# Last two norms of a vision tower as one, with the expert routing split 8 and 24 tiles

### What does this kernel compute?

```python
h = _L0_tok_ref(...)                       # patches, two windowed blocks
h = concatenate([cls_tok, h], axis=1)
h = h + _L0_attn_ref(_layernorm(h), ...)   # four layers
h = h + _L0_ffn_ref(_layernorm(h), ...)    # experts, below

def _layernorm(x, eps=1e-5):               # the "final norm"
    return (x - mean(x)) / sqrt(var(x) + eps)

def _L0_ffn_ref(x, gamma, beta, Wr, br, W1, b1, W2, b2):
    EPS = 1e-05                            # the "expert norm": again a norm of x
    xn = (x - mu) * rsqrt(var + EPS) * gamma + beta
    logits = xn @ Wr + br                  # 8 experts
    top_vals, top_idx = top_k(logits, 2)
    w = softmax(top_vals)                  # two weights for each token
    w_full = sum over k of w[k] * one_hot(top_idx[k])
    for e in range(8):
        he = gelu(xn @ W1[e] + b1[e])      # 64 -> 128
        y = y + (he @ W2[e] + b2[e]) * w_full[..., e, None]
    return y
```

### What does the change do?

The two norms become one pass that writes the product of both scales: a root of the variance times (1 + EPS) plus EPS squared. Inside it TensorE makes the logits of the first 8 tiles (before the fifth variance product) and VectorE picks their experts ahead of its fourth multiply. The logits of the other 24 tiles are made behind the first and the second group of expert products, 12 in each; their picks stand ahead of weighting steps 4 and 5 and their weights are computed at step 8. The transposes are four of 8 tiles each, not five with some of 4; the last three come at groups 6, 7 and 8, and their stores stand in the transfer queue ahead of the spread transfers of mixes 16, 18 and 20. A Gelu on a scrap tile is put ahead of the experts' first function on ScalarE.

```diff
--- before.py
+++ after.py
@@ -123,8 +123,8 @@
         pe_w = sb("pe_w", [PIX, P])
         pe_v = sb("pe_v", [P, CV_N])
         pe_a = sb("pe_a", [P, P])
-        rows = sb("rows", [P, 3])
-        floor, live, eps = (rows[:, n:n + 1] for n in range(3))
+        rows = sb("rows", [P, 4])
+        floor, live, eps, eps_sq = (rows[:, n:n + 1] for n in range(4))
         top = sb("top", [P, 2])
         fold = sb("fold", [P, 2, 2, P])
         tw = sb("tw", [P, 2, TW_N])
@@ -196,7 +196,7 @@
         def layer_norm(block, it, width, source, parts, ones=True, ready=None, early=None, between=None, also=None,
                        plain=None, dve_squares=(2, 5), squares_given=False, act_given=(), variances_given=0, ahead=2,
-                       var_banks=(4, 5), preload=True):
+                       var_banks=(4, 5), preload=True, root=(1.0, None)):
@@ -251,7 +251,7 @@
                         if it or k >= RS:
                             act.wait_ge(s_xn, done(k - RS))
                         act.activation(rs[:, (it * CH + k) % RS, 0:width], banks[var_banks[k % NV]][:, 0:width],
-                                       ACT.Abs_reciprocal_sqrt, bias=eps).then_inc(s_rs, 1)
+                                       ACT.Abs_reciprocal_sqrt, scale=root[0], bias=root[1] or eps).then_inc(s_rs, 1)
             @block.vector
             def _(dve):
@@ -1466,6 +1466,7 @@
                              lv[:, it, LV["f1"]:LV["f1"] + 2], lv[:, it, LV["f2"]:LV["f2"] + 1], norms + 1,
                              after=h_added if it == LAYERS - 1 else None, shared=4)
+            norms = 6 + 2 * LAYERS
             lg = sbl("lg", [TT, NT, U])
             r1 = sbl("r1", [TT, NT, U])
             r2 = sbl("r2", [TT, NT, U])
@@ -1485,7 +1486,7 @@
             weight = KS[:, :].rearrange("p (n c) -> p n c", c=CW)
             ob = raw
-            TURNS = ((0, 0, 8), (4, 8, 12), (12, 12, 20), (20, 20, 28), (24, 28, 32))
+            TURNS = ((0, 0, 8), (8, 8, 16), (16, 16, 24), (24, 24, 32))
             s_wd = [sem(f"moe_weights_out_{n}") for n in range(len(TURNS))]
             s_wb = [sem(f"moe_weights_spread_{n}") for n in range(RING)]
             wd = nc.dram_tensor("moe_weights", (U, NT, TT), F32, kind="Internal").ap()
@@ -1493,16 +1494,18 @@
                 "logits", "step", "diff", "edge", "wt", "wtev", "up", "gelu", "gated", "down", "acc", "yt", "yev",
                 "out0", "out1")}
-            PARTS = (0, 12, NT)
+            PARTS = (0, 8, NT)
             STEPS = 17
             taken = [0]
-            def route_logits(pe, half):
-
-                for n in range(PARTS[half], PARTS[half + 1]):
+            def route_logits(pe, a, b):
+
+                pe.wait_ge(s_xn, norms * CH + b // TPC)
+                for n in range(a, b):
                     last = pe.matmul(banks[6][0:TT, n * U:(n + 1) * U], XN[:, n * TT:(n + 1) * TT],
                                      mw[:, MW["r"]:MW["r"] + U], start=True, stop=True)
-                last.then_inc(sm["logits"], 1)
+                if b in PARTS:
+                    last.then_inc(sm["logits"], 1)
             def then(dve, ins):
@@ -1627,7 +1630,7 @@
                 UNITS, MIXES = CH * U, CH * EXP
                 GROUPS, PER = MIXES // 2, EXP // 2
                 UP = (0, 1, 2, 3)
-                TURN_AT = {8: 2, 9: 3, 10: 4}
+                TURN_AT = {6: 1, 7: 2, 8: 3}
                 def finished(g):
@@ -1647,9 +1650,9 @@
                         k, u = divmod(i, U)
                         e, h = divmod(u, 2)
                         if u == 0:
-                            pe.wait_ge(s_xn, (7 + 2 * LAYERS) * CH + k + 1)
+                            pe.wait_ge(s_xn, norms * CH + k + 1)
                         if i == 2:
-                            pe.wait_ge(s_rs, 16 * CH)
+                            pe.wait_ge(s_rs, (norms + 1) * CH)
                         if h == 0 and i >= 4:
                             pe.wait_ge(sm["gelu"], i - 2)
                         r = slice(h * C, (h + 1) * C)
@@ -1670,9 +1673,8 @@
                     for g in range(GROUPS + PER):
                         if g in TURN_AT:
                             weights_turned(pe, TURN_AT[g])
-                        if g == 1:
-                            pe.wait_ge(s_xn, 16 * CH)
-                            route_logits(pe, 1)
+                        if g in (1, 2):
+                            route_logits(pe, *((PARTS[1], 20) if g == 1 else (20, NT)))
                         k = finished(g)
                         if k is not None:
                             pe.wait_ge(sm["acc"], (k + 1) * EXP)
@@ -1690,17 +1692,17 @@
                                 up(4 * g + u)
                         if g == 0:
                             weights_turned(pe, 0)
-                            weights_turned(pe, 1)
                         if behind:
                             down(2 * (g - 1))
                             down(2 * (g - 1) + 1)
                 @block.scalar
                 def _(act):
+                    act.activation(junk[:, :], junk[:, :], ACT.Gelu)
                     for g in range(GROUPS + PER):
                         if g == 0:
                             edge(act, 0)
-                        if g == 2 * PER - 2:
+                        if g == PER:
                             edge(act, 1)
                         if g in TURN_AT:
                             weights_stored(act, TURN_AT[g])
@@ -1724,18 +1726,17 @@
                                                bias=mv[:, MV["f1"] + e:MV["f1"] + e + 1]).then_inc(sm["gelu"], 1)
                         if g == 0:
                             weights_stored(act, 0)
-                            weights_stored(act, 1)
                 @block.vector
                 def _(dve):
                     weigh(dve, 0)
                     for m in range(MIXES):
                         k, e = divmod(m, EXP)
-                        if m == 3:
+                        if m == 4:
                             pick_first(dve, 1)
-                        if m == 6:
+                        if m == 5:
                             pick_second(dve, 1)
-                        if m == EXP + 4:
+                        if m == EXP:
                             weigh(dve, 1)
                         dve.wait_ge(s_wb[m % RING], 32 * (m // RING + 1))
                         dve.wait_ge(sm["down"], m + 1)
@@ -1760,9 +1761,8 @@
                 @block.sync
                 def _(sp):
-                    sp.wait_ge(s_var, 16 * CH)
+                    sp.wait_ge(s_var, (norms + 1) * CH)
                     weights_out(sp, 0)
-                    weights_out(sp, 1)
                     for m in range(MIXES + EXP + 2):
                         k, e = divmod(m - 2 * EXP - 4, EXP)
                         if e == 0 and 0 <= k < CH:
@@ -1770,8 +1770,8 @@
                             store(sp, k, 0)
                             if k < CH - 1:
                                 store(sp, k, 1)
-                        if 2 * EXP + 4 <= m < 2 * EXP + 2 + len(TURNS):
-                            weights_out(sp, m - 2 * EXP - 2)
+                        if m in (2 * EXP, 2 * EXP + 2, 2 * EXP + 4):
+                            weights_out(sp, m // 2 - EXP + 1)
                         if m < MIXES:
                             weights_spread(sp, m)
                     sp.wait_ge(sm["yev"], CH)
@@ -1780,19 +1780,14 @@
                         sp.wait_ge(sm[f"out{k}"], 16 * stores(CH - 2 + k))
-            norms = 6 + 2 * LAYERS
             normal = lambda k: XN[:, k * CW:(k + 1) * CW]
-
-            def normalised(e, k):
-                e.wait_ge(s_xn, norms * CH + k + 1)
             def first_part(pe, k):
                 if k == 4:
-                    pe.wait_ge(s_xn, (norms + 1) * CH + PARTS[1] // TPC)
-                    route_logits(pe, 0)
+                    route_logits(pe, 0, PARTS[1])
             def route_first_part(dve, k):
-                if k == CH - 3:
+                if k == 3:
                     pick_first(dve, 0)
                     pick_second(dve, 0)
@@ -1801,10 +1796,8 @@
             layer_norm(block, norms, CW, lambda k: ycols(k * CW, CW),
-                       lambda k, r: [(normal(k), ycols(k * CW, CW), r)], ready=summed, var_banks=(6, 7))
-            layer_norm(block, norms + 1, CW, normal, lambda k, r: [(normal(k), normal(k), r)],
-                       ready=normalised, early=route_first_part,
-                       between=first_part, var_banks=(2, 3, 4, 5), preload=False)
+                       lambda k, r: [(normal(k), ycols(k * CW, CW), r)], ready=summed, early=route_first_part,
+                       between=first_part, var_banks=(2, 3, 7), root=(1.0 + EPS, eps_sq))
             experts(block)
@@ -1842,8 +1835,8 @@
     one = np.ones((C, C), np.float32) / C
     one[0] = 0.0
     c["spread"] = diagonal(one)
-    rows = np.tile(np.array([[-MAX, 1.0, EPS]], np.float32), (C, 1))
```

(3 more changed lines are left out.)

### Where does the old version spend its time?

The page is one execution under the profiler, slowest core; times in us unless marked ns, Lnnn a source line. Parts: engine busy times, 40 slices in busy tenths (PEclk is TensorE's granted clock), DMA queues, the critical chain, the costliest instruction groups (busy, mean ns, idle before and its releaser), DMA issues.

```text
span 862.3 us, 22006 instructions; the slowest of 8 cores (857.3 to 862.3 us)
## 1 busy us (share of the span) xinstructions
PE 779.7 (90%) x8959; PEld 457.5 (53%) x8959; DVE 481.7 (56%) x819; ACT 563.0 (65%) x1092; POOL 281.1 (33%) x273
## 2 busy tenths in 40 slices
PE   6979999889899997998999899998989996989994
PEld 3546676533576764455744664485358434543442
DVE  4566666536566674266755582657266656353431
ACT  1566776578576765766777668677767776356662
POOL 4044555303345553030600240052006000255663
PEclk9979999989699998999999999999999998799997
DMA  4070000000000000000000000000000000546762
GB/s 94 5 201 20 17 20 14 3 0 2 18 16 19 20 11 1 1 26 27 1 1 1 2 1 1 0 2 1 1 1 1 1 1 1 112 105 127 147 152 49
DMA packets 31914, 26.29 MB, mean 30 GB/s; under 512 B 19829, under 2 KB 30453, under 8 KB 31654
## 3 DMA queue, kind: packets, MB, share of 16 engines
q1 hardware_dynamic: 31422, 24.78, 12.8%
q10 hardware_dynamic: 392, 0.09, 0.1%
HBM read 20.08 MB, written 1.81 MB: 25 GB/s over the span
## 4 chain that ended last, share of the span: by engine, by line
PE 72%; ACT 14%; DVE 6%; issue 4%; POOL 1%; DMA 0%; POOLq 0%; ACTq 0%; DVEq 0%; SPq 0%
PE psum L234 9%; PE psum L395 8%; PE psum L386 8%; PE psum L764 6%; PE psum L1656 5%; PE psum L1665 4%; PE psum L1230 3%; ACT probT L859 3%; PE psum L1241 3%; ACT prob L866 3%; PE psum L1144 2%; PE psum L1219 2%; PE psum L789 2%; PE psum L1361 2%; PE psum L713 2%
## 5 line engine op out<-in xcount | busy, mean ns | idle before, releaser
L943 POOL TENSOR_TENSOR ssb<-ssb,smax 128x784 f32<-128x784 f32 x64 | 96.1, 1502 | 113.3 <-DVE smax L918 113.0
L234 PE MATMUL psum<-KS,spread 128*128 128x396 f32 (+1 forms) x240 | 102.0, 552 | 8.0 <-ACT KS L247 2.8
L253 ACT ACTIVATE rs<-psum,rows 128x396 f32<-128x396 f32 (+1 forms) x128 | 74.5, 589 | 52.7 <-PE psum L234 49.0
L859 ACT ACTIVATE probT<-psum 128x392 f32<-128x392 f32 x128 | 57.2, 496 | 51.4 <-PE psum L764 51.1
L1723 ACT ACTIVATE hid<-psum,mv 128x396 f32<-128x396 f32 x128 | 65.2, 591 | 34.0 <-PE psum L1656 34.0
L1321 POOL TENSOR_TENSOR qs<-raw,qm 99x512 f32<-99x512 f32 x16 | 17.2, 1077 | 205.2 <-DVE qm L1291 205.2
L386 PE MATMUL psum<-XN,w1p 64*128 64x396 f32 (+1 forms) x384 | 75.8, 520 | 5.8 <-ACT hid L415 3.5
L1744 DVE SCALAR_TENSOR_TENSOR pos<-psum,mv,KS 128x396 f32<-128x396 f32 x64 | 39.9, 629 | 68.7 <-PE psum L1665 59.6
L415 ACT ACTIVATE hid<-psum,lv 128x396 f32<-128x396 f32 x128 | 63.3, 609 | 21.8 <-PE psum L386 21.7
L234 PEld LDWEIGHTS psum<-KS,spread 128*128 128x128 f32 x240 | 45.2, 206 | 59.2 <-issue 18.7
L764 PE MATMUL psum<-ident,prob 113*128 113x113 f32 x512 | 66.8, 276 | 8.5 <-issue 3.8
(11 more groups left out here) (215 smaller groups left out, 1511.0 us busy)
## 6 DMA issues: line engine op xcount, KB each, us to landing
KS<-moe_weights SPq DMA_DIRECT2D x128, 99.0 KB, 3.4
Y<-qk SPq DMA_DIRECT2D x224, 12.2 KB
lw<-in_lin_w SPq DMA_DIRECT2D x4, 512.0 KB, 10.3
pos<-in_positions SPq DMA_DIRECT2D x1, 1584.0 KB, 10.9
out<-raw SPq DMA_DIRECT2D x14, 99.0 KB
tw<-in_tok_w SPq DMA_DIRECT2D x2, 512.0 KB, 5.7
rel<-in_rpb_rev SPq DMA_DIRECT2D x49, 3.1 KB, 2.5
mw<-in_moe_w SPq DMA_DIRECT2D x1, 520.0 KB
```

The lines of the kernel that those rows point to most:

```text
L234: pe.matmul(banks[var_banks[k % NV]][:, 0:width], spread[:, :], square_of(k), start=True, stop=True).then_inc(s_var, 1)
L253: act.activation(rs[:, (it * CH + k) % RS, 0:width], banks[var_banks[k % NV]][:, 0:width], ACT.Abs_reciprocal_sqrt, bias=eps).then_inc(s_r ...
L859: act.activation(probT[:, g % 2, m, :, :].rearrange("p j (c n) -> p (j c) n", c=2), banks[4 + m].rearrange("p (x n) -> p x n", n=C)[:, :, ...
L943: pool.tensor_tensor(ssb[:, i % 3, :, :], ssb[:, i % 3, :, :], smax[:, i % 3, :].unsqueeze(2).broadcast_to([P, U, WIN]), ALU.subtract).the ...
```

### What were the times without the change?

| what | value |
|---|---|
| median of 3 runs | 864.27 us (863.45 to 865.09) |
| profiled execution, its own time | 864.11 us |
| span of its slowest core | 862.3 us (all cores 857.3 to 862.3) |
| PE / ScalarE / VectorE / GpSimd busy | 779.7 / 563.0 / 481.7 / 281.1 us |
| mean granted TensorE clock | 0.96 |
| first tile of the final norm to the first expert mix weighted | 706.9 to 743.4 us |
| last mix weighted | 849.5 us |

### Faster or slower?

Run time went down by 1.0%.

| | before | after |
|---|---|---|
| median of the runs (4 and 4) | 863.91 us | 855.8 us (854.34 to 857.02) |
| ratio to before | | 0.9899, 95% interval 0.9885 to 0.9912 |
| profiled execution, its own time | 864.11 us | 856.1 us |
| span of its slowest core | 862.3 us (core 0) | 854.1 us (core 6) |
| mean granted TensorE clock, by core | 0.958 to 0.963 | 0.957 to 0.975 |

The prediction was 856.2 us. The kernel is about 8 us or 1.0% faster.

A forecast was written before the change was run, and what follows sets the result against it. A serial chain was taken to bound the kernel from the last layer's end to the first weighted mix, and TensorE behind that. 11.4 us won, less 2 and 1.5 given back, made about 8 us less: 856.2 us, range 851.5 to 861.0.

The forecast's parts named there:

- The sum up to the first mixes: From the last layer's end to TensorE's end of the last 12 tiles' logits: about 732.5 instead of 743.9, 11.4 us less.
- TensorE, not the weights' transfer, would be the later of the two at the first mix: At the first mix: first weight there near 729 us, TensorE done with products and logits at about 732.5 us, so later.
- The give-back of the late picks and weights: Behind the first mix: VectorE's 17 operations on 24 tiles instead of 20, 0.6 us each instead of 0.50, lose about 2 us.
- The give-back of the store blocks: Eight stores each ahead of mixes 16, 18 and 20, 3.7 us a block, were to cost 1.5 us more waiting.
- The case that the prediction named for a slower kernel: Store blocks delay spread transfers fully, adjacent picks drain TensorE: 12 us or more given back, 867 us; chance of slower 0.05.

### Why was the prediction right in its time, by errors that cancel?

The time of 855.8 us was forecast as 856.2. The mechanism was right (one pass shortens the chain to the first weighted mix, and the moved picks and stores give part of it back), but that the number came out so close is luck: more was won than forecast up to the first weighted mix, 14.5 us and not 11.4, and more was given back behind it, 5.4 us and not 3.5. The sum was 7.9 us, the traces show 9.1 us in the mean of the cores, and only the slowest core, which makes the time, gained about 8.

A mix is one chunk of 396 columns through one expert; there are 64, from 0 to 63. Marks are given in us behind the last sum, the end of the last addition of the last layer, as the mean over the cores.

The main cause of the measured outcome is the single pass. The kernel before with the two norms made one and nothing else took 855.04 us, a ratio of 0.9892 to before; the changed kernel has 0.9899. The changed kernel with the norm put back as two passes took 863.96 us, a ratio of 0.9996. The second pass was not hidden behind anything: the logits of the first tiles, the picks, the weights and their way through DRAM hang on it in one serial chain. With the single pass alone the first logits started 8.3 us sooner (2.8 us behind the last sum on the slowest core instead of 11.1), and the first weighted mix came 8.4 us sooner behind the last sum of the layer (27.7 us instead of 36.1, mean of the cores), and the last mix still 8.7 us sooner.

The new routing (8 and 24 tiles, with its moved logits, transposes and stores) is neutral in the total, for a reason: it shortens the start and lengthens the rest. Alone it brought the first mix from 36.1 to 29.1 us, 7.0 us sooner, and the last mix from 141.8 to 142.5, 0.7 us later. The prediction didn't separate the two parts; its sum credited the new routing with a gain that the runs show to be paid back.

- *The sum up to the first mixes, forecast as 11.4 us less, was mis-sized.* At the first weighted mix it was 14.5 us (21.6 us behind the last sum instead of 36.1). The picks took 0.29 us an operation on 8 tiles, not up to 0.36. The logits of the first 8 tiles took 1.49 us and those of the last 12 took 2.27 us, where 2.6 and 3.9 had been reckoned from a stretch at low clock: in both stretches the granted clock was 1.0 (2.4 GHz). The 12 tiles between them ran at low clock and took 4.07 us, as reckoned (3.9). One difference saved nothing: one load of ScalarE's tables (1.28 us) stands ahead of the copy of the first weights instead of two: in the kernel before they stood at 726.62 and 728.75 us, on the two sides of the Tanh, and now a single one, at 715.74 us, serves the Gelu and the Tanh; but the copy did not wait for the second load, it started 0.04 us behind the end of the turning product (731.93 us, lines below). The Trainium skill, page "ScalarE: Activation LUTs", section "Table sets: the hidden batching unit", says that tables are loaded in named sets and not one by one; the trace agrees, with one load of 1.28 us for two functions.
- *That TensorE, not the weights' transfer, would be the later of the two at the first mix, was wrong.* VectorE waited 10.68 us for the transfer. From the first store to the first spread transfer it took 6.2 us (721.18 to 727.41), where 3.7 had been reckoned for eight stores from the time of twelve. 1.44 of it is the landing of the last store, which the queue waits for before it spreads. The start of the stores came about 2 us sooner than reckoned, so the first mix was weighted 22.2 us behind the last sum on that core, where the transfer had been forecast for about 22.5 (near 729 us, with the last sum at 706.5). The prediction compared it with TensorE's end of the last 12 tiles' logits, which stand behind the first mix's products; these products alone its own numbers put at 728.6 us. TensorE was used meanwhile for the last logits, so the order cost little.
- *The give-back of the late picks and weights, forecast as 2 us, was about right in size, but part of its cause was not reckoned.* 2.6 us were lost up to mix 12 (26.4 us from mix 0 to 12 instead of 23.8). Larger operations (0.56 instead of 0.50 us) explain about 1 us for the 15 of full size. Behind it stands a pause of TensorE: 3.43 us in one piece on all eight cores of the changed kernel, ended by VectorE behind its picks. In the pause or up to 1 us behind it the granted clock falls to half, at 33 to 36 us behind the last sum and for 3.4 to 6.8 us; neither the kernel before nor the one with the single pass alone has that fall, nor a pause of over 2 us there. With the late picks moved apart the total did not move (855.45 us), and neither did the pause: it was now 3.24 us long on seven cores, and TensorE waited in it for Gelus that stood on ScalarE behind the Tanh of the late picks, and ScalarE had stood idle for 7.3 to 7.9 us until these picks ended. The change had moved this Tanh two groups forward, and no run moves it back. In that kernel the fall of the clock stayed away on three of eight cores; mix 12 came there at 47.2 to 47.7 us, on the other five at 48.6 to 49.5, 1.9 us between the means. But the three still took 25.2 us from mix 0 to 12, so about 1.4 of the 2.6 us is there without a fall, and at most about 1.2 is left for the clock; and at the last mix the three and the five were level (133.3 and 133.2 us).
- *The give-back of the store blocks, forecast as 1.5 us, was under-sized.* Between mixes 19 and 24 it was 2.7 us. Three blocks of eight stores, 3.7 to 4.5 us of queue time each (4.48, 3.82 and 3.75 us on core 6), stand in the transfer queue with only two mixes' spread transfers between them. With the last two blocks moved to mixes 23 and 27 this stretch took 8.4 us instead of 11.9, and the last mix came 1.7 us sooner; the rest came back as a wait behind the last block and the output stores. The case that the prediction named for a slower kernel, 12 us or more given back, did not come: 5.4 us were.

The turning product and the copy of the first weights in the kernel before (start, us, engine, line, operation, idle before):

```profile
731.63 0.30 PE L1570 MATMUL psum<-ident,r 99*128 99x99 f32 x1 [4.04 <-DVE r L1562]
731.97 0.25 ACT L1580 ACTIVATE wT<-psum 128x99 f32<-128x99 f32 x1
```

TensorE's least busy 4 us among the late picks of the kernel before, on its slowest core, and then the pause and the fall of the clock on the changed kernel's slowest core (columns: stretch, length, busy us of PE, PEld, DVE, ACT, POOL, granted clock, DMA share, GB/s):

```profile
746.85:750.85 4.00, 2.43 (x16) 0.93 (x15) 3.79 (x9) 2.03 (x4) 1.14 (x2) 1.00 0.66 130
```

```profile
740.00:742.00 2.00, 0.53 (x4) 0.00 (x0) 1.90 (x4) 0.00 (x0) 0.84 (x1) 1.00 0.46 151
742.00:744.00 2.00, 0.04 (x2) 0.07 (x3) 1.93 (x5) 0.70 (x3) 0.11 (x1) 1.00 0.54 175
744.00:746.00 2.00, 2.00 (x8) 0.75 (x10) 1.10 (x3) 1.47 (x4) 1.86 (x2) 0.60 0.45 134
746.00:748.00 2.00, 2.00 (x10) 0.64 (x6) 1.90 (x4) 1.07 (x2) 1.10 (x2) 0.55 0.41 122
748.00:750.00 2.00, 2.00 (x15) 1.00 (x14) 1.76 (x4) 1.30 (x3) 0.24 (x1) 1.00 0.86 143
```

In the changed kernel TensorE is busy 0.57 us out of 4 while VectorE is busy 3.83; then PE reads 2.00 of 2.00, which looks like a full engine, with 8 and 10 records instead of 15. The share of busy time hides the loss; the clock column and the count show it. The Trainium skill, page "TensorE: Matmul & The Clock Gate", section "What's actually happening", says that the gate follows how busy the array has been recently and that the point of its changes is not tied to the kernel; the trace agrees, with the idle stretch just ahead of the fall and with three cores of eight that escaped it in one kernel.

What stays open: how the 2.6 us up to mix 12 divide exactly between the larger operations, the pause and the clock; what the places of the Tanh and of the late weights cost; and why the gain of the later stores is 1.7 us in the trace but not clear of noise in the time (ratio 0.987, 0.9844 to 0.9896, against 0.9899, 0.9885 to 0.9912; with the late picks apart as well, 855.35 us against 855.45 with the stores left in place).

### What carries over to other kernels?

Where a serial chain leads into a stage that runs at one engine's pace, undo each half of a change alone: here removing a pass from the chain was worth 8.7 us to the end, and a split that started the stage 7 us sooner was worth nothing, since it moved the same small operations and stores into the stage itself. Follow the lead at several marks of the stage (here mixes 0, 12, 19, 24 and 63) and not only at its ends; it shows each give-back as a step with a place. Where work on one engine is moved, look at where the operations that wait for it stand on the other engines: here a Tanh that had been moved two groups forward stood ahead of Gelus, and with the late picks apart ScalarE stood idle for over 7 us until it could run it, and TensorE for 3.24 us behind it. When TensorE is planned to pause for some microseconds, reckon the work behind the pause at half clock as well, and then look whether the loss is still there at the end; here 1.9 us at mix 12 were gone at the last.

### What did the runs show of the hardware that was not expected?

- About 4 us with TensorE nearly idle, in a stretch that was otherwise full, were followed by a fall of the clock on some cores and not on others of one execution, with the same program and nearly the same timing (five of eight fell, one of them ahead of that stretch). Mix 12 came 1.9 us later where it fell, the last mix at the same time.
- With the single pass alone the clock was at half for 3.4 us from 5 us behind the last sum, on all eight cores, though TensorE had not been idle for more than 0.7 us at a time just ahead of it; 24 records of the small logit products (16 columns) stood there. The last variance products took 4.55 us. The changed kernel, with 16 such records at that place, had no fall there, and they took 2.95 us.
